# Stack transfers in six pieces and an earlier expert count, in a three-layer transformer block on one core

## The chip, the cores and the metric

The kernel runs on one core of a Trainium2 chip. The metric is the device time of one execution in microseconds; lower is better. TensorE does the matrix products, VectorE (DVE) and ScalarE (ACT) the elementwise work, GpSimd (POOL) elementwise work and indirect transfers, and SyncE (SP) issues most DMA transfers. Times inside an execution are microseconds from the start of its span.

## The reference

The input is x of shape (8, 512, 128): 8 batches of 512 tokens. Three layers follow each other, each adding to x:

```python
x = x + 0.5 * ffn(layernorm(x))     # first FFN layer, names f_...
x = x + attention(layernorm(x))     # attention layer with rotary embedding, names a_...
x = x + 0.5 * ffn(layernorm(x))     # second FFN layer, the same weights, names f_...
```

and `ffn` holds an attention of its own and a mixture of experts:

```python
x = x + softmax(q k^T / sqrt(8)) v @ Wo + bo        # 16 heads of 8, q, k, v = layernorm(x) @ Wqkv + bqkv
xt = layernorm(x)
probs = softmax(xt @ gate_w)                        # 8 experts
gate, expert = max(probs), argmax(probs)
moe = (gelu(xt @ W1[expert] + b1) @ W2[expert] + b2) * gate
res = gelu(xt @ rW1 + rb1) @ rW2 + rb2              # residual MLP, for all tokens
coef = softmax(xt @ coef_w + coef_b)
x = x + moe * coef[0] + res * coef[1]
```

## The kernel before

Every layer has its own blocks of code; a block begins when all engines have ended the one before it.

**Projection (`project`).** 16 items, n = 0 to 15, are the q and the k of the 8 batches in turn. Each is computed by TensorE and split into three bf16 parts (ScalarE, VectorE, GpSimd; `when_split` waits for the third). SP then stores the three parts to `q_dram` or `k_dram` (384 KB, L519), and behind every k also that batch's V (288 KB, L523). The parts stand in a ring of 6 slots (`SLOTS`), and ScalarE starts item n only when the store of item n - 6 has landed (`part_slot`; ScalarE's L592 in the FFN layers). V has a ring of 2 (`v_slot`; VectorE's L637). In the FFN layers an item takes about 1.67 us, in the attention layer about 3.1.

Batch 0's first half of the "stacks" is loaded from the same queue. `q_stack` and `k_stack` hold, for half the heads, six rows of parts per head, so that one bf16 matmul gives an fp32-like product. `load_parts` issues 12 loads for a half: for two groups m of heads three pieces of 3, 2 and 1 part slots, each one load of q (a part repeated over the slots, 96, 64 or 32 KB) and one of k. Before the change all 12 stand in SP's queue behind item 7's stores, after a wait for the stores of items 0 and 1:

```python
if n == SLOTS + 1:

    sp.wait_ge(stored[0], 16)
    sp.wait_ge(stored[1], 16)
    load_parts(k, sp, 0, 0, 0, loads[0])
```

**Attention (`attend`).** TensorE's first `score_queries` waits for all 12 loads (`loaded[0]`), its 17th (item 16 of 32) for the other half (`loaded[1]`), which SP issues (L685, L687) only when all of the projection's stores have landed. VectorE takes the maximum of each score tile (L974); before that it clears `ps_o` with two memsets (L959). Score tiles stand in a ring of 3. With 32 reductions a batch VectorE sets the pace of the first tiles.

**Mixture (`mixture`).** After the gate's logits VectorE works out the softmax, the chosen expert as a one-hot `pick` and its bf16 form `pick16` (L1393), and signals `picked`. TensorE's `count` multiplies `pick16` with two constant matrices (L1259, L1260) into `ps_l`: for each expert the tokens ahead of a token, and the totals. VectorE waits for `counted`, sums over tiles (L1397 to L1402), works out which expert each slot of 256 rows has and every token's position (to L1429), and signals `routed`. Then GpSimd scatters the 32 tiles of tokens to `sorted_dram` (L1499), SP fetches expert weights (L1195) and, when all scatters have landed, the sorted rows (L1199). Meanwhile TensorE runs the residual MLP of the 8 batches: `res_up(b)` is 4 fp32 matmuls that show as 8 instructions (L1242), `res_down(b, par)` 16 that show as 32 (L1251), with ScalarE's Gelu between (L1337) and VectorE's `add_res` behind (L1436 to L1448). TensorE's order is written out by hand:

```python
res_up(0)
res_up(1)
res_down(0, 0)
count()
res_up(2)
res_down(1, 1)
```

Then 23 slots follow: `turn` transposes the rows (L1284), VectorE copies the numbers of the rows and makes `feat` (L1460, L1461), `go_up` (L1297), Gelu (L1350), `go_down` (L1310), VectorE's bias add (L1469), and GpSimd scatters the results back (L1507).

Of the kernel before, what the change touches and what calls it, by code (L numbers as in the profile page):

```python
# [28 lines left out]
BATCH, SEQ, D = 8, 512, 128  # L29
HEADS, DH = 16, 8  # L30
# [10 lines left out]
PAIRS = HEADS // 2  # L41
ROW_TILE = 64
# [5 lines left out]
SLOTS = TOKENS // ROWS + EXPERTS - 1  # L48
# [409 lines left out]
def project(k, rope, loads, name, shared=None, when_moved=None, when_loaded=None):  # L458
# [5 lines left out]
    SLOTS = 6  # L464
    TURNS = 3
    LAG = 2
    with ExitStack() as ctx:  # L467
        def sb(n, shape, dt=F32):
            return ctx.enter_context(nc.sbuf_tensor(f"{name}_{n}", shape, dt))
# [23 lines left out]
        def by_vector(n):  # L493

            return rope and n % 2 == 1
# [14 lines left out]
        @block.sync  # L510
        def _(sp):
            if rope:
                for f in range(2):
                    for s in range(2):
                        sp.dma_start(table[f * P // 2:(f + 1) * P // 2, s],
                                     by_member(k.a["rope"][s])[f]).then_inc(t_loaded, 16)
            for n, (b, s) in enumerate(items):
                when_split(sp, n)
                sp.dma_start((k.q_dram, k.k_dram)[s][b].rearrange("i p t -> p i t"),  # L519
                             part[:, n % SLOTS]).then_inc(stored[n % SLOTS], 16)  # L520
                if s == 1:
                    sp.wait_ge(v_moved, b + 1)
                    sp.dma_start(k.v_dram[b], v_out[:, b % 2].rearrange("p t h w -> p (t h w)")  # L523
                                 ).then_inc(v_stored[b % 2], 16)
                if n == SLOTS + 1:

                    sp.wait_ge(stored[0], 16)
                    sp.wait_ge(stored[1], 16)
                    load_parts(k, sp, 0, 0, 0, loads[0])

        @block.tensor
        def _(pe):
# [39 lines left out]
        def _(act):  # L572
# [6 lines left out]
            for n, (b, s) in enumerate(items):  # L579
                part_slot(act, n)  # L580
                if rope:
                    if n >= LAG:
                        second_part(n - LAG)
                    act.wait_ge(whole, n + 1)
# [4 lines left out]
                else:  # L589
# [8 lines left out]
                    if n >= 1:  # L598
                        second_part(n - 1)
            for n in range(N - LAG if rope else N - 1, N):  # L600
                second_part(n)

        @block.vector
        def _(dve):
# [15 lines left out]
            for n, (b, s) in enumerate(items):  # L620
                if rope:
                    dve.wait_ge(projected, n + 1)
                    if n >= TURNS:
# [3 lines left out]
                                      ALU.mult).then_inc(taken, 1)  # L627
                    if n >= LAG:
                        rests(n - LAG)
                    if n > LAG and by_vector(n - LAG - 1):  # L630
                        third_part(dve, n - LAG - 1)
# [37 lines left out]


STACK_LOADS = 12


def load_parts(k, sp, b, par, half, sem):

    pairs = slice(half * PAIRS // 2, (half + 1) * PAIRS // 2)
    for m in range(2):
        def rows(slot, n):
            at = m * ROW_TILE + slot * DH
            return slice(at, at + n * DH)  # L680

        q, kk = (parts[b].rearrange("i (f m d p) t -> f m i d (p t)", f=2, m=2, d=DH)[half, m]
                 for parts in (k.q_dram, k.k_dram))
        for slot, n, i in ((0, 3, 0), (3, 2, 1), (5, 1, 2)):
            sp.dma_start(k.q_stack[par][rows(slot, n), pairs, :],  # L685
                         q[i].unsqueeze(0).to_broadcast([n, DH, PAIRS // 2 * SEQ])).then_inc(sem, 16)
            sp.dma_start(k.k_stack[par][rows(slot, n), pairs, :], kk[0:n]).then_inc(sem, 16)  # L687


def load_v(k, sp, b, par, sem):  # L690
# [3 lines left out]
def attend(k, loads, stores, w_out, w_groups, bias, dst, name, ps_o=None, follow=None):  # L694
# [27 lines left out]
    with ExitStack() as ctx:  # L722
# [89 lines left out]
        def _(sp):  # L812
# [4 lines left out]
            for r in range(BATCH + 1):  # L817
# [5 lines left out]
                if r < BATCH - 1:  # L823
                    sp.wait_ge(loaded[0], 16 * STACK_LOADS * (r + 1))
                    if r >= 1:
# [6 lines left out]
                if r < BATCH - 1:  # L832
                    sp.wait_ge(loaded[1], 16 * STACK_LOADS * (r + 1))
                    if r >= 1:
# [6 lines left out]
        def _(pe):  # L841
# [10 lines left out]
            def score_queries(r, n):  # L852

                pair, t = divmod(n, TPB)
                if n == 0:
                    pe.wait_ge(loaded[0], 16 * STACK_LOADS * (r + 1))
                if n == TILES_Q // 2:
                    pe.wait_ge(loaded[1], 16 * STACK_LOADS * (r + 1))
                await_ring("queries", r * UNITS + n)
# [234 lines left out]
def mixture(k, z, ps_l, first, out, name):  # L1094
# [16 lines left out]
    with ExitStack() as ctx:  # L1111
# [123 lines left out]
        @block.tensor  # L1235
        def _(pe):
            def res_up(b):

                for c in range(FC):
                    if not isinstance(b, int) or b >= 1:  # L1240
                        pe.wait_ge(r_gelu, FC * b - FC + c + 1)
                    pe.matmul(ps_h[:, c], w1_of(res, c), k.x_feat[:, bass.ds(b * SEQ, SEQ)],  # L1242
                              start=True, stop=True).then_inc(r_up, 1)

            def res_down(b, par):
                pe.wait_ge(r_gelu, FC * b + FC)
                if not isinstance(b, int) or b >= 2:
                    pe.wait_ge(r_added, TPB * b - TPB)
                for t in range(TPB):
                    for c in range(FC):  # L1250
                        last = pe.matmul(ps_y[:, par, t * P:(t + 1) * P], hidden[:, par, c, t * P:(t + 1) * P],  # L1251
                                         w2_of(res, c), start=(c == 0), stop=(c == FC - 1))
                last.then_inc(r_down, 1)

            def count():

                pe.wait_ge(picked, 1)
                every = pick16[:].rearrange("p t e -> p (t e)")
                pe.matmul(ps_l[:, 1, 0:TILES * E], k.before_ones[:], every, start=True, stop=True)  # L1259
                pe.matmul(ps_l[:, 1, TILES * E:], k.all_ones[:], every, start=True,  # L1260
                          stop=True).then_inc(counted, 1)

            res_up(0)
            res_up(1)
            res_down(0, 0)
            count()
            res_up(2)
            res_down(1, 1)
            with pe.Fori(1, BATCH // 2 - 1) as i:
                res_up(2 * i + 1)  # L1270
                res_down(2 * i, 0)
                res_up(2 * i + 2)
                res_down(2 * i + 1, 1)
            res_up(BATCH - 1)
            res_down(BATCH - 2, 0)
            res_down(BATCH - 1, 1)

            def turn(n, s):

                pe.wait_ge(rows_loaded[s], 16 * ((n - s) // STEP) + 16)  # L1280
                if not isinstance(n, int) or n >= 2:
                    pe.wait_ge(moved, n - 1)
                for r in range(R):
                    last = pe.transpose(ps_l[:, s % 2, r * P:(r + 1) * P], rows_in[:, s, r, 0:D],  # L1284
                                        k.ident[:])
                last.then_inc(turned, 1)

            def go_up(n, s):
                pe.wait_ge(w_loaded[s], 16 * ((n - s) // STEP) + 16)
                pe.wait_ge(moved, n + 1)  # L1290
                for c in range(FC):
                    if isinstance(n, int) and n < 2:
                        pe.wait_ge(r_gelu, FC * BATCH)
                    elif c % 2 == 0:
                        pe.wait_ge(gelu, FC * n - 2 * FC + c + 2)
                    at = FC * (s % 2) + c
                    last = pe.matmul(ps_h[:, at // 2, at % 2 * ROWS:(at % 2 + 1) * ROWS],  # L1297
                                     w1_of(weights[:, s], c), feat[:, s % 2, :], start=True, stop=True)
                    if c % 2 == 1:
                        last.then_inc(up, 1)  # L1300

            def go_down(n, s):
                pe.wait_ge(gelu, FC * n + FC)
                if isinstance(n, int) and n < 2:
                    pe.wait_ge(r_added, TPB * BATCH)
                else:
                    pe.wait_ge(out_moved, n - 1)
                for r in range(R):
                    for c in range(FC):
                        last = pe.matmul(ps_y[:, s % 2, r * P:(r + 1) * P],  # L1310
                                         hidden[:, s % 2, c, r * P:(r + 1) * P],
                                         w2_of(weights[:, s], c), start=(c == 0), stop=(c == FC - 1))
                last.then_inc(down, 1)

            def one(n, s):
                if not isinstance(n, int) or n + 1 < SLOTS:
                    turn(n + 1, (s + 1) % STEP)
                go_up(n, s)
                if not isinstance(n, int) or n >= 1:
                    go_down(n - 1, (s - 1) % STEP)  # L1320

            pe.wait_ge(routed, 3)
            turn(0, 0)
            over_slots(pe, one, 0)
            go_down(SLOTS - 1, (SLOTS - 1) % STEP)
# [324 lines left out]
```

## Time and profile before

| | |
|---|---|
| median of 3 runs | 1727.59 us (1725.81 to 1727.67) |
| profiled execution | 1727.23 us, its span 1725.4 us |
| mean granted TensorE clock | 0.909 |
| busy: PE | 1446.2 us (84%) |
| busy: DVE | 1304.1 us (76%) |
| busy: ACT | 1147.9 us (67%) |
| busy: POOL | 606.9 us (35%) |
| DMA | 151.07 MB, mean 88 GB/s |

PE is TensorE's matmuls, PEld its weight loads, SPq SP's issuing of transfers. The granted clock is a share of 2.4 GHz; the rows show 1.0 or 0.5 (1.2 GHz), and values between where it changes inside the window. The three layers lie at about 0 to 646, 646 to 1083 and 1083 to 1725 us.

### The profile page before, as it was taken

To read this page: it belongs to the slowest core of one execution; us is meant where nothing else is said; L and a number is where in the kernel's file an instruction comes from. 1 tells how busy PE (TensorE), PEld (TensorE's weight loads), DVE (VectorE), ACT (ScalarE), POOL (GpSimd) and SP (SyncE) were. 2 spreads that over 40 slices of the span, in tenths; PEclk is the share of its full clock that TensorE was granted. 3 is DMA by queue.
4 is the path that set the end of the run, shared out by engine and by line. 5 is a ranking of instruction groups with operands and counts; after the bars stand their busy time and mean duration, and the time that the engine had idled before them with its cause. 6 is when DMAs were issued, how large, how long until landed. Compare 5 with 4: busy or idle time off the path is not lost. (4 is left out here: it accounts for less than half of the span.)

```text
span 1725.4 us, 32559 instructions
## 1 busy us (share of the span) xinstructions
PE 1446.2 (84%) x12048; PEld 632.3 (37%) x12048; DVE 1304.1 (76%) x1950; ACT 1147.9 (67%) x1651; POOL 606.9 (35%) x913
## 2 busy tenths in 40 slices
PE   2579999999898947389999999458999999989894
PEld 1212222222777944112222223321222222367793
DVE  7499999996652237899999996749999999655222
ACT  5648898897332424368898896555898888743241
POOL 5532333332144544422323331253233333115453
PEclk9869999999698988779999999677999999969897
DMA  8622222211023741522222210062222221002475
GB/s 231 220 72 60 71 74 71 68 55 23 1 73 118 216 128 62 176 76 59 72 69 73 67 51 20 1 223 76 59 73 70 69 73 49 22 1 77 130 217 159
DMA packets 102457, 151.07 MB, mean 88 GB/s; under 512 B 23472, under 2 KB 71872, under 8 KB 101559
## 3 DMA queue, kind: packets, MB, share of 16 engines
q1 hardware_dynamic: 91178, 139.45, 26.3%
q0 software_dynamic: 11136, 9.72, 1.9%
q8 instruction: 90, 1.47, 0.4%
q14 instruction: 53, 0.43, 0.1%
HBM read 98.41 MB, written 51.26 MB: 87 GB/s over the span
## 5 line engine op out<-in xcount | busy, mean ns | idle before, releaser
L974 DVE TENSOR_REDUCE maxes<-f_att_ring 128x2 f32<-128x1024 f32 x512 | 605.6, 1219 | 27.5 <-PE f_att_ring L862 5.6
L1017 ACT ACTIVATE f_att_probs<-f_att_ring 128x1024 f32<-128x1024 f32 x512 | 518.8, 1025 | 64.2 <-PE f_att_ring L883 56.2
L903 PE MATMUL f_psl<-f_att_probs,v 128*9 128x256 f32 x4096 | 320.9, 386 | 3.5 <-DVE f_att_inverse L964 3.2
L974 DVE TENSOR_REDUCE maxes<-a_att_ring 128x2 f32<-128x1024 f32 x256 | 302.8, 1219 | 13.4 <-PE a_att_ring L862 2.4
L1017 ACT ACTIVATE a_att_probs<-a_att_ring 128x1024 f32<-128x1024 f32 x256 | 259.5, 1025 | 31.6 <-PE a_att_ring L883 27.7
L862 PE MATMUL f_att_ring<-k_stack,q_stack 48*128 48x512 bf16 x1024 | 207.2, 404 | 69.7 <-PEq L1535 35.7
L883 PE MATMUL f_att_ring<-q_stack,k_stack 51*128 51x512 bf16 x1024 | 203.4, 394 | 1.9 <-DVE maxes L974 1.9
L1350 ACT ACTIVATE f_moe_hidden<-f_moe_psh,f_moe_weights 128x256 f32<-128x256 f32 x184 | 76.9, 471 | 127.4 <-PE f_moe_psh L1297 126.6
L903 PE MATMUL a_att_ps_o<-a_att_probs,v 128*9 128x256 f32 x2048 | 160.0, 385 | 1.7 <-DVE a_att_inverse L964 1.6
L862 PE MATMUL a_att_ring<-k_stack,q_stack 48*128 48x512 bf16 x512 | 103.5, 403 | 36.4 <-PEq L467 19.4
L1507 POOL DMA_INDIRECT done_dram<-f_moe_rows_out,f_moe_row_token x92 | 90.5, 984 | 106.1 <-DVE f_moe_rows_out L1469 92.1
L883 PEld LDWEIGHTS f_att_ring<-q_stack,k_stack 51*128 51x128 bf16 x1024 | 49.2, 93 | 208.6 <-DVE maxes L974 109.8
L903 PEld LDWEIGHTS f_psl<-f_att_probs,v 128*9 128x9 f32 x4096 | 61.3, 88 | 144.5 <-issue 137.6
L862 PEld LDWEIGHTS f_att_ring<-k_stack,q_stack 48*128 48x128 bf16 x1024 | 50.6, 94 | 170.4 <-ACT f_att_probs L1017 90.7
L1035 POOL COPY f_att_m_thrice<-maxes 128x48 f32<-128x48 f32 x64 | 14.4, 224 | 265.5 <-DVE maxes L974 265.5
L883 PE MATMUL a_att_ring<-q_stack,k_stack 51*128 51x512 bf16 x512 | 101.7, 394 | 0.9 <-DVE maxes L974 0.9
L1297 PE MATMUL f_moe_psh<-f_moe_feat,f_moe_weights 128*128 128x256 f32 x368 | 92.1, 395 | 1.3 <-issue 1.1
L1310 PEld LDWEIGHTS f_moe_psy<-f_moe_weights,f_moe_hidden 128*128 128x128 f32 x736 | 89.1, 192 | 2.3
L1310 PE MATMUL f_moe_psy<-f_moe_weights,f_moe_hidden 128*128 128x128 f32 x736 | 89.3, 275 | 0.0
L1499 POOL DMA_INDIRECT sorted_dram<-f_z,f_moe_position x64 | 64.0, 1001 | 63.6 <-issue 41.2
L1052 POOL DMA_DIRECT2D q_stack<-f_att_m_part x128 | 76.7, 599 | 19.0 <-POOL f_att_m_part L1046 18.9
L1460 DVE COPY f_moe_row_token<-f_moe_rows_in 128x2 uint32<-128x2 uint32 x46 | 8.8, 191 | 95.4 <-DMA done_dram<-f_moe_rows_out,f_moe_row_token 71.6
(202 smaller groups left out, 1916.5 us busy)
## 6 DMA issues: line engine op xcount, KB each, us to landing
f_moe_weights<-in_mlp SPq DMA_DIRECT2D x46, 578.0 KB, 3.9
q_stack<-q_dram SPq DMA_DIRECT2D x96, 96.0 KB
k_stack<-k_dram SPq DMA_DIRECT2D x96, 96.0 KB
v<-v_dram SPq DMA_DIRECT2D x24, 288.0 KB, 6.5
q_dram<-f_proj_part SPq DMA_DIRECT2D x16, 384.0 KB, 3.3
k_dram<-f_proj_part SPq DMA_DIRECT2D x16, 384.0 KB, 3.1
q_stack<-q_dram SPq DMA_DIRECT2D x96, 64.0 KB
k_stack<-k_dram SPq DMA_DIRECT2D x96, 64.0 KB
```

Of the source, the lines that this page charges most:

```text
L862: last = pe.matmul(out[:, m], k.q_stack[r % 2][rows_of(m, MAX_ROW), pair, t * P:(t + 1) * P], k.k_stack[r % 2][rows_of(m, MAX_ROW), pair, ...
L883: last = pe.matmul(out[:, m], k.k_stack[b % 2][rows, pair, kt * P:(kt + 1) * P], k.q_stack[b % 2][rows, pair, :], start=True, stop=True)
L903: last = pe.matmul(ps_o[32 * g:32 * g + VW, j % 2, q], v_sb[b % 2][:, kt, 4 * j + g, :], probs[:, (8 * j + 2 * kt + g // 2) % PROBS, g % 2 ...
L974: dve.tensor_reduce(by_pair[:, quarter, :, c], ring_slot("queries", r * UNITS + w), AX.X, ALU.max).then_inc(q_maxed, 1)
L1017: act.activation(probs[:, v % PROBS], ring_slot("keys", b * UNITS + v), ACT.Exp, scale=SCALE).then_inc(exp_done, 1)
L1035: pool.tensor_copy(m_thrice[:].rearrange("p (m i c) -> p m i c", m=2, i=PARTS), maxes[:, quarter * HM:(quarter + 1) * HM].rearrange("p (m ...
L1052: pool.dma_start(k.q_stack[b % 2][at:at + PARTS, pairs, :], m_part[m * MR // 2:(m + 1) * MR // 2, quarter, :]).then_inc(m_loaded[quarter], 16)
L1297: last = pe.matmul(ps_h[:, at // 2, at % 2 * ROWS:(at % 2 + 1) * ROWS], w1_of(weights[:, s], c), feat[:, s % 2, :], start=True, stop=True)
L1310: last = pe.matmul(ps_y[:, s % 2, r * P:(r + 1) * P], hidden[:, s % 2, c, r * P:(r + 1) * P], w2_of(weights[:, s], c), start=(c == 0), sto ...
L1350: act.activation(hidden[:, s % 2, c, 0:ROWS], ps_h[:, at // 2, at % 2 * ROWS:(at % 2 + 1) * ROWS], ACT.Gelu, bias=b1_of(weights[:, s], c)) ...
L1499: pool.indirect_dma_start(sorted_dram, bass.IndirectOffsetOnAxis(position[:, t:t + 1], 0), z[:, t, :], None).then_inc(scattered, 16)
L1507: pool.indirect_dma_start(k.done_dram, bass.IndirectOffsetOnAxis(row_token[:, s, r:r + 1], 0), rows_out[:, s, r, :], None, bounds_check=TO ...
```

## The change

Two edits. In `project` the 12 loads of batch 0's first half no longer stand together behind item 7; two of them (one piece) follow the stores of each of items 8 to 13, and the wait for the stores of items 0 and 1 is ahead of the first. `load_parts`, which attention uses for all other halves, issues the same 12 loads in the same order as before. In `mixture`, in TensorE's order, `count()` moves from behind `res_down(0, 0)` to directly behind `res_up(0)`.

```diff
     SLOTS = 6
     TURNS = 3
     LAG = 2
+    EARLY = SLOTS + 2
...
-                if n == SLOTS + 1:
-
+                if n == EARLY:
                     sp.wait_ge(stored[0], 16)
                     sp.wait_ge(stored[1], 16)
-                    load_parts(k, sp, 0, 0, 0, loads[0])
+                if 0 <= n - EARLY < len(STACK_PIECES):
+                    load_piece(k, sp, 0, 0, 0, loads[0], STACK_PIECES[n - EARLY])
...
+STACK_PIECES = [(m, *slots) for m in range(2) for slots in ((0, 3, 0), (3, 2, 1), (5, 1, 2))]
+
+
+def load_piece(k, sp, b, par, half, sem, piece):
+
+    m, slot, n, i = piece
+    pairs = slice(half * PAIRS // 2, (half + 1) * PAIRS // 2)
+    at = m * ROW_TILE + slot * DH
+    rows = slice(at, at + n * DH)
+    q, kk = (parts[b].rearrange("i (f m d p) t -> f m i d (p t)", f=2, m=2, d=DH)[half, m]
+             for parts in (k.q_dram, k.k_dram))
+    sp.dma_start(k.q_stack[par][rows, pairs, :],
+                 q[i].unsqueeze(0).to_broadcast([n, DH, PAIRS // 2 * SEQ])).then_inc(sem, 16)
+    sp.dma_start(k.k_stack[par][rows, pairs, :], kk[0:n]).then_inc(sem, 16)
 
 
 def load_parts(k, sp, b, par, half, sem):
 
...
+    for piece in STACK_PIECES:
+        load_piece(k, sp, b, par, half, sem, piece)
...
             res_up(0)
+            count()
             res_up(1)
             res_down(0, 0)
-            count()
             res_up(2)
             res_down(1, 1)
```

## Rows read from the trace of the kernel before

**Rows 1.** Chain that ended last, second mixture: start us, us, what.
```profile
1564.97 1.11 POOL sorted_dram L1499
...
1607.91 1.98 DMA f_moe_rows_in<-sorted_dram
```

**Rows 2.** Timeline, second mixture's head: start, us, engine, line, names [idle before <-releaser].
```profile
1548.61 0.29 DVE L1393 CAST f_moe_pick<-f_moe_pick 128x256 bf16<-128x256 f32 x1
...
1548.99 0.69 ACT L1337 ACTIVATE f_moe_hidden<-f_moe_psh,res 128x512 f32<-128x512 f32 x1 [0.42 <-PE f_moe_psh L1242]
...
1555.68 0.10 PEld L1259 LDWEIGHTS f_psl<-f_moe_pick,before_ones 128*128 128x128 bf16 x1
...
1556.21 0.42 DVE L1397 COPY f_moe_scan<-f_psl 128x256 f32<-128x256 f32 x1 [7.31 <-PE f_psl L1260]
```

**Rows 3.** Timeline, first mixture's head.
```profile
473.73 0.29 DVE L1393 CAST f_moe_pick<-f_moe_pick 128x256 bf16<-128x256 f32 x1
...
481.17 0.42 DVE L1397 COPY f_moe_scan<-f_psl 128x256 f32<-128x256 f32 x1 [7.15 <-PE f_psl L1260]
```

**Rows 4.** Timeline, first FFN layer, end of projection and start of attention.
```profile
60.34 0.84 SPq L685 DMA_DIRECT2D q_stack<-q_dram  x1
...
67.82 0.39 SPq L519 DMA_DIRECT2D q_dram<-f_proj_part  x1
...
75.81 0.69 ACT L592 ACTIVATE f_proj_part<-f_proj_ps,b_qk 128x512 bf16<-128x512 f32 x1 [9.46 <-DMA q_dram<-f_proj_part]
...
83.89 1.46 PE L862 MATMUL f_att_ring<-k_stack,q_stack 48*128 48x512 bf16 x6 [17.57 <-PEq L1535]
...
84.97 7.94 DVE L974 TENSOR_REDUCE maxes<-f_att_ring 128x2 f32<-128x1024 f32 x7
...
86.26 0.72 SPq L685 DMA_DIRECT2D q_stack<-q_dram  x1
...
101.15 0.10 PEld L862 LDWEIGHTS f_att_ring<-k_stack,q_stack 48*128 48x128 bf16 x2 [1.29 <-DMA k_stack<-k_dram]
```

**Rows 5.** Windows there: us, engines' busy (PE, PEld, DVE, ACT, POOL), PEclk, DMA share, GB/s.
```profile
62.00:64.00 2.00, 2.00 (x11) 1.11 (x9) 1.56 (x3) 2.00 (x5) 1.59 (x2) 1.00 0.28 86
...
70.00:72.00 2.00, 0.00 (x0) 0.00 (x0) 0.00 (x0) 0.00 (x0) 0.00 (x0) 0.56 1.05 377
```

**Rows 6.** Timeline, second mixture, end of the residual and first slots.
```profile
1603.26 0.69 DVE L1448 SCALAR_TENSOR_TENSOR x_tok<-y_tok,x_tok  x1
...
1610.02 1.26 PE L1284 MATMUL f_psl<-ident,f_moe_rows_in 128*128 128x128 f32 x4 [8.05 <-DMA f_moe_rows_in<-sorted_dram]
...
1611.43 3.75 PE L1297 MATMUL f_moe_psh<-f_moe_feat,f_moe_weights 128*128 128x256 f32 x8
...
1619.67 1.89 PE L1297 MATMUL f_moe_psh<-f_moe_feat,f_moe_weights 128*128 128x256 f32 x8
...
1623.40 1.89 PE L1297 MATMUL f_moe_psh<-f_moe_feat,f_moe_weights 128*128 128x256 f32 x8
```

**Rows 7.** Windows where TensorE has just fallen idle, columns as in rows 5.
```profile
439.00:440.00 1.00, 0.17 (x2) 0.00 (x0) 1.00 (x6) 0.00 (x0) 0.00 (x0) 1.00 0.00 0
...
442.00:443.00 1.00, 0.00 (x0) 0.00 (x0) 0.99 (x2) 1.00 (x3) 1.00 (x3) 0.65 0.00 0
...
1606.00:1606.50 0.50, 0.00 (x0) 0.00 (x0) 0.00 (x0) 0.00 (x0) 0.50 (x1) 0.75 0.06 17
```

**Rows 8.** Timeline, attention layer and second FFN layer, the same places.
```profile
702.94 1.15 POOL L507 TENSOR_TENSOR a_proj_part<-a_proj_rest,a_proj_part 128x512 bf16<-128x512 f32 x1
...
726.42 1.46 PE L862 MATMUL a_att_ring<-k_stack,q_stack 48*128 48x512 bf16 x6 [19.38 <-PEq L467]
...
728.95 0.70 SPq L685 DMA_DIRECT2D q_stack<-q_dram  x1
...
1158.58 1.47 PE L862 MATMUL f_att_ring<-k_stack,q_stack 48*128 48x512 bf16 x6 [18.09 <-PEq L1535]
...
1160.63 0.72 SPq L685 DMA_DIRECT2D q_stack<-q_dram  x1
```

More of the change, by code:

```diff
@@ L671 @@
 STACK_LOADS = 12
-def load_parts(k, sp, b, par, half, sem):
[L676 to L687, printed above, removed]
+STACK_PIECES = [(m, *slots) for m in range(2) for slots in ((0, 3, 0), (3, 2, 1), (5, 1, 2))]
[9 more added lines that the diff above has]
+    sp.dma_start(k.k_stack[par][rows, pairs, :], kk[0:n]).then_inc(sem, 16)
+def load_parts(k, sp, b, par, half, sem):
+    for piece in STACK_PIECES:
+        load_piece(k, sp, b, par, half, sem, piece)
 def load_v(k, sp, b, par, sem):
```

## The prediction

> **What bounds the kernel now.** I read three things of the profile in this order. First the table of busy times: no engine is busy over 84% of the span, so the kernel is a row of stages and each has its own bound. Then the chain that ended last, inside the second mixture. It runs from VectorE's position arithmetic into 32 indirect scatters on GpSimd, then the first row fetch, and then the expert slots on TensorE [rows 1]. What starts the scatters earlier starts the slots earlier, until something else ends last. Third, the timeline at both places of the change.
>
> At the mixture's head VectorE finishes `pick16` at 1548.90 (1548.61 + 0.29). TensorE ends `res_up(0)` at about 1548.97: the Gelu of its last chunk starts at 1548.99 behind TensorE. The count's weight load comes only at 1555.68, because `res_up(1)` and `res_down(0, 0)` stand in front of it, and VectorE idles 7.31 us until 1556.21 [rows 2]. The first mixture is alike: the cast ends at 474.02, the scan starts at 481.17 [rows 3].
>
> At the projection SP issues twelve stack loads from 60.34 on, and the store of item 8 leaves at 67.82 instead of about 61. ScalarE idles 9.46 us until 75.81, when that store has landed [rows 4]. That looks like a stall to be had back. But attention's first scores start at 83.89 and SP finds all stores landed at 86.26 [rows 4], and the DMA columns say why: during the loads the mean busy share of 16 DMA engines is 0.28 at 86 GB/s, while the stores later run at 1.05 and 377 GB/s [rows 5]. The loads keep a few engines busy and leave the others idle; a store, spread over all, completes only behind them.
>
> **The count.** Nothing is added; two bf16 matmuls and a wait move ahead of 8 + 32 instructions. From the count's weight load to VectorE's scan it takes 0.53 us (1555.68 to 1556.21) [rows 2]. The wait now ends at the cast's end plus about 0.15 for the semaphore: 1549.05, so the scan starts at 1549.6, 6.6 us earlier. In the first mixture 474.02 + 0.15 + 0.53 = 474.7 against 481.17: 6.5 us. Sum 13.1. Queued behind the new wait is `res_up(1)`; it loses 0.1 to 0.3 us, and ScalarE's Gelus with it. SP's expert-weight fetches and GpSimd's scatters hang on the same arithmetic and move along, with nothing in front of them.
>
> Is the residual late next? Its TensorE work ends at 1601.97 and VectorE's part at 1603.95; the rows' transposes started at 1610.02, 8.05 us after TensorE fell idle [rows 6]. Moved by 6.6 they start at 1603.4. The residual ends before that on TensorE, 0.2 late included, and within 0.2 of where VectorE needs to be free. So the 6.6 goes through; I cost the collision at 0, at most 0.3 per mixture.
>
> **What the shorter gap gives back.** In the old gap the granted clock fell from 1.0 to 0.5 at about 1606.2, 4.2 us after the last matmul; the shortest such delay that I found is 3.1 us (last matmul at 439.17, fall in the slice from 442 to 443) [rows 7]. The new gap is 1.4 us, then two transposes, then a last 0.7 us wait for `feat`. So TensorE should stay at 2.4 GHz instead of restarting at 1.2. From the first expert's up projection to the third's it took 8.24 us (1611.43 to 1619.67), while a slot in the steady state takes 3.73 (1619.67 to 1623.40), of which the up projection is 1.89 [rows 6]. Warm, two ups and one down are 2 x 1.89 + 1.84 = 5.6, that is 2.6 less. The first mixture restarts alike, which I take from the second's rows. The bounds are 0 (the clock falls all the same) and 5.2; I take 5.1 in sum, as a gap of 1.4 is far from 3.1.
>
> **The stack loads.** The same 12 loads and 16 + 8 stores are issued, two loads behind each of items 8 to 13. The order in SP's queue changes, the work of the few busy DMA engines does not. Its size from rows: twelve loads by themselves take from 86.26 to 101.15, where TensorE goes on with item 16: 14.9 us [rows 4]. Eight stores of 384 KB at 377 GB/s are 8 x 1.04, four of V (288 KB) 4 x 0.78 [rows 5], together 11.4. Sum 26.3; measured from the first load to the landing of all stores 86.26 - 60.34 = 25.9. So these engines drain one queue without a gap, and any order ends near 86.3. In the new order the last stack piece has only the stores of items 14 and 15 and the last V store behind it, 2 x 1.04 + 0.78 = 2.9. `loaded[0]`, on which the first scores wait, is thus complete at 86.26 - 2.9 = 83.4, 0.5 before the 83.89 of now. The projection's engines finish some 7 us earlier, and then TensorE waits. For the second FFN layer 1160.63 - 2.9 = 1157.7 against 1158.58: 0.9 less [rows 8]. In the attention layer production is slower: item 8 is only ready at 704.09, and the few engines, which had their loads from 701.07 on, can now idle 0 to 3.0 us before it [rows 8]. I take 1.2, since the V store ahead still drains: 728.95 - 2.9 + 1.2 = 727.25 against 726.42, 0.8 more. A second small gain: VectorE's two memsets (about 1.0 us) stood in front of its first reduce at 84.97, 1.08 after the first matmul, where the scores were ready after some 0.65; now they are done while TensorE waits. That is 0.45 in each of three layers. Sum: -0.5 - 0.9 + 0.8 - 1.35 = -1.9. The second half of the loads still starts when all stores have landed and lands at 101.2; VectorE reaches item 16 at 84.97 + 16 x 1.13 = 103.1, so 1 us earlier still fits. Bounds for this part: all gaps closed with no engine in the way, -19 (7, 7 and 5 us); the last piece landing behind all stores, +3 per layer.
>
> The trace's few busy engines have a rule beside them. The Trainium skill (DMA: Bandwidth & Descriptors, the section on why a DMA increments its semaphore by 16) says a copy is split over the largest number of engines up to 16 that divides the slowest dimensions of both sides. By that rule the pieces with three, two and one parts run on 3, 2 and 8 engines, and the first two engines carry 4 x (32 + 32 + 4) = 272 KB of stack; at a sixteenth of 377 GB/s that is an estimate of 11.8 us before latency. It speaks against this half of the change, and the share of 0.28 agrees with it.
>
> **The sum.** The profiled execution took 1727.2 us (span 1725.4 and 1.8 around it), 0.4 under the median of the runs. -13.1 - 5.1 - 1.9 = -20.1: 1707.1.
>
> **Rivals.**
> (a) The clock falls in the short gap, or the transposes are too sparse to hold it. For it: the fall depends on what ran before, and a few transposes are little work. Against: the delays seen. Time 1727.2 - 13.1 - 1.9 = 1712.2.
> (b) The interleaving does free the projection: engines are shared better than the one-queue sum says, and attention starts with the projection's end. For it: the visible 9.46 us stall. Against: the sum closes within 0.4 us. Time 1727.2 - 18.2 - 19 = 1690.
> (c) The stack's last piece lands with or behind the last stores, as SP may itself be held up at issue while the few engines are full: +3 per layer instead of -1.9: 1727.2 - 18.2 + 9 = 1718.
> (d) Slower than before: mixed with stores, the loads drain worse, so the 26 us of every projection grow. The place is the wait for `loaded[0]` ahead of the first scores. It decides from 20 / 3 = 6.7 us per layer on, a drain slower by a quarter; at one half, 13 us per layer, the time is 1727.2 - 18.2 + 39 = 1748. Against: the same transfers mix with the stores behind them today.
> (e) That the count would not start earlier because `pick16` comes too late is excluded by the rows; that it delays the residual beyond the rows costs at most 0.3.
>
> **How the numbers follow.** Forecast 0.66, (a) 0.12, (b) 0.06, (c) 0.12, (d) 0.04. The predicted time is 1707. The forecast's own range is 1703 to 1711. The range of 8 in 10 reaches to (a) and towards (c) on the upper side and a partial (b) below: 1700 to 1716. A change under 0.2% (3.5 us) cannot be told from none in this kernel's runs. Faster holds for forecast, (a), (b) and (c): 0.95. Same 0.01, slower 0.04, from (d).
>
> **What would show it.** Count: VectorE's scan at 7 to 8 us after the first residual matmul in both mixtures, idle before it under 1 us. Clock: 1.00 from the residual through the first slots, and 5.6 us from first to third up projection. Stack: ScalarE's 9.5 us wait gone, and in its place TensorE waiting for `k_stack` or `q_stack` ahead of its first score; all stores landed within 1 us of now. The prediction is wrong if attention starts more than 2 us before or after its old distance from the projection's first store, or if the transposes still start at a clock of 0.5.

## The result, and the profile after

| | before | after |
|---|---|---|
| median | 1726.84 us (1725.81 to 1727.67, 4 runs) | 1710.19 us (1707.79 to 1711.23, 4 runs) |
| ratio | | 0.9901, 95% interval 0.9889 to 0.9913 |
| profiled execution, its span | 1727.23, 1725.4 us | 1707.79, 1706.0 us |
| mean granted clock | 0.909 | 0.915 |

Faster by 1.0% (16.6 us in the medians), where 20 us were forecast: 1710.19 us against 1707. The profiled execution of after is the fastest of its four; the other three spans are 1708.1 to 1709.4.

The busy times of the page of after. TensorE is busy 7 us less with the same number of instructions, at a higher mean clock:

```profile
PE 1439.1 (84%) x12048; PEld 630.3 (37%) x12048; DVE 1305.2 (77%) x1950; ACT 1147.8 (67%) x1651; POOL 604.7 (35%) x913
```

In the mixture, lines of after are 5 higher than before (L1397 is L1402, L1297 is L1302), L862 is L867 and L974 is L979; in the projection they are 1 higher (L592 is L593), and the stack loads L685 and L687 are L684 and L686.

**The count.** Timeline of after, second mixture's head, answering to [rows 2]:

```profile
1537.02 0.69 ACT L1342 ACTIVATE f_moe_hidden<-f_moe_psh,res 128x512 f32<-128x512 f32 x1 [0.28 <-PE f_moe_psh L1247]
...
1537.20 0.28 PE L1264 MATMUL f_psl<-f_moe_pick,before_ones 128*128 128x256 bf16 x1 [0.22 <-DVEq L1399]
...
1537.63 0.42 DVE L1402 COPY f_moe_scan<-f_psl 128x256 f32<-128x256 f32 x1 [0.54 <-PE f_psl L1265]
```

VectorE's idle time ahead of the scan is 0.54 us where it was 7.31, and TensorE pays 0.22 for it. Since each execution is shifted as a whole, I measure inside stages. From VectorE's first maximum over the gate's logits (L1373, now L1378) to the scan it took 13.68 us in the first mixture (467.49 to 481.17) and 13.84 in the second (1542.37 to 1556.21); now it is 7.08 in both (465.59 to 472.67, 1530.55 to 1537.63): 6.60 and 6.76 less.

**The clock.** First slots of after, in the first mixture and then in the second, answering to [rows 6]; then two windows of the second, with the columns of [rows 5]:

```profile
526.11 0.86 PE L1289 MATMUL f_psl<-ident,f_moe_rows_in 128*128 128x128 f32 x4 [0.85 <-DMA f_moe_rows_in<-sorted_dram]
...
527.86 1.97 PE L1302 MATMUL f_moe_psh<-f_moe_feat,f_moe_weights 128*128 128x256 f32 x8 [0.90 <-issue]
...
533.62 1.89 PE L1302 MATMUL f_moe_psh<-f_moe_feat,f_moe_weights 128*128 128x256 f32 x8
...
1592.16 0.89 PE L1289 MATMUL f_psl<-ident,f_moe_rows_in 128*128 128x128 f32 x4 [1.95 <-DMA f_moe_rows_in<-sorted_dram]
1593.33 2.98 PE L1302 MATMUL f_moe_psh<-f_moe_feat,f_moe_weights 128*128 128x256 f32 x8 [0.28 <-issue]
...
1600.76 1.89 PE L1302 MATMUL f_moe_psh<-f_moe_feat,f_moe_weights 128*128 128x256 f32 x8
```

```profile
1590.00:1591.00 1.00, 0.21 (x2) 0.02 (x1) 0.75 (x3) 0.00 (x0) 0.00 (x0) 1.00 0.00 0
...
1594.00:1595.00 1.00, 1.00 (x4) 0.80 (x4) 0.00 (x0) 0.30 (x1) 0.00 (x0) 0.57 0.91 305
```

TensorE's gap ahead of the transposes fell from 8 us to 0.85 and 1.95. In the first mixture the clock stays at 1.00, and from the first to the third up projection it takes 5.76 us where it was 8.23. In the second the transposes and the start of the first up projection still run at 1.00, and then the clock falls: 7.43 us where it was 8.24.

**The stack loads.** End of the projection and start of attention in the first FFN layer of after, answering to [rows 4]; then three windows of before and the same three of after:

```profile
70.00 0.69 ACT L593 ACTIVATE f_proj_part<-f_proj_ps,b_qk 128x512 bf16<-128x512 f32 x1 [0.21 <-DMA k_dram<-f_proj_part]
...
73.24 2.56 SPq L524 DMA_DIRECT2D v_dram<-f_proj_v_out  x1
...
76.42 0.69 DVE L638 TENSOR_TENSOR f_proj_v_out<-f_proj_psv,b_v 128x512 f32<-128x512 f32 x1 [3.21 <-DMA v_dram<-f_proj_v_out]
...
84.89 1.46 PE L867 MATMUL f_att_ring<-k_stack,q_stack 48*128 48x512 bf16 x6 [17.45 <-DMA k_stack<-k_dram]
...
85.54 4.62 DVE L979 TENSOR_REDUCE maxes<-f_att_ring 128x2 f32<-128x1024 f32 x4 [3.57 <-PE f_att_ring L867]
...
87.53 0.73 SPq L684 DMA_DIRECT2D q_stack<-q_dram  x1
```

```profile
62.00:68.00 6.00, 4.33 (x21) 2.30 (x19) 3.69 (x5) 4.35 (x8) 5.00 (x4) 1.00 0.24 81
68.00:76.00 8.00, 0.00 (x0) 0.00 (x0) 0.00 (x0) 0.19 (x1) 0.00 (x0) 0.64 0.94 331
76.00:84.00 8.00, 0.11 (x2) 0.14 (x4) 3.14 (x4) 3.97 (x7) 3.55 (x4) 0.50 0.55 193
```

```profile
62.00:68.00 6.00, 4.71 (x22) 2.76 (x22) 4.74 (x6) 5.29 (x11) 3.73 (x3) 1.00 0.81 283
68.00:76.00 8.00, 0.00 (x0) 0.00 (x0) 2.44 (x4) 4.28 (x8) 4.72 (x5) 0.74 0.72 261
76.00:84.00 8.00, 0.00 (x0) 0.00 (x0) 1.66 (x3) 0.00 (x0) 3.22 (x1) 0.50 0.59 214
```

ScalarE's 9.46 us wait is 0.21 and the transfers are evened out (0.81, 0.72, 0.59 instead of 0.24, 0.94, 0.55). Yet nothing ends sooner. The first score now waits for a stack load, and stands 36.36 us behind the projection's first store (48.53 to 84.89) where it stood 36.30 (47.59 to 83.89). VectorE's wait for a store of V is not gone but cut in two: 2.77 and 3.21 us, where it was one of 10.79 us before. SP's longest issues of V stores there take 2.56 and 2.01 us (1.89 before).

### The profile page after: what moved, and what is told of

The parts are those of the page before. It is cut to its first block and busy times, and to the rows that moved or that the text cites. A ratio compares the mean times of both kernels' runs of the same rounds, so it can differ in the third digit from the quotient of the medians.

```text
span 1706.0 us, 32559 instructions
## 1 busy us (share of the span) xinstructions
PE 1439.1 (84%) x12048; PEld 630.3 (37%) x12048; DVE 1305.2 (77%) x1950; ACT 1147.8 (67%) x1651; POOL 604.7 (35%) x913
## 5 line engine op out<-in xcount | busy, mean ns | idle before, releaser
L979 DVE TENSOR_REDUCE maxes<-f_att_ring 128x2 f32<-128x1024 f32 x512 | 605.8, 1220 | 32.2 <-PE f_att_ring L867 10.4
L979 DVE TENSOR_REDUCE maxes<-a_att_ring 128x2 f32<-128x1024 f32 x256 | 303.0, 1220 | 15.9 <-PE a_att_ring L867 4.9
L1022 ACT ACTIVATE a_att_probs<-a_att_ring 128x1024 f32<-128x1024 f32 x256 | 259.5, 1025 | 31.7 <-PE a_att_ring L888 27.8
L867 PE MATMUL f_att_ring<-k_stack,q_stack 48*128 48x512 bf16 x1024 | 206.2, 403 | 70.3 <-DMA k_stack<-k_dram 39.0
L867 PE MATMUL a_att_ring<-k_stack,q_stack 48*128 48x512 bf16 x512 | 103.3, 404 | 36.3 <-DMA k_stack<-k_dram 20.7
L867 PEld LDWEIGHTS f_att_ring<-k_stack,q_stack 48*128 48x128 bf16 x1024 | 50.3, 94 | 170.8 <-ACT f_att_probs L1022 90.7
L1302 PE MATMUL f_moe_psh<-f_moe_feat,f_moe_weights 128*128 128x256 f32 x368 | 89.1, 386 | 1.8 <-issue 1.8
L1342 ACT ACTIVATE f_moe_hidden<-f_moe_psh,res 128x512 f32<-128x512 f32 x64 | 43.8, 687 | 56.0 <-PE f_moe_psh L1247 56.0
```

The lines of the kernel that those rows point to most:

```text
L867: last = pe.matmul(out[:, m], k.q_stack[r % 2][rows_of(m, MAX_ROW), pair, t * P:(t + 1) * P], k.k_stack[r % 2][rows_of(m, MAX_ROW), pair, ...
L979: dve.tensor_reduce(by_pair[:, quarter, :, c], ring_slot("queries", r * UNITS + w), AX.X, ALU.max).then_inc(q_maxed, 1)
L1022: act.activation(probs[:, v % PROBS], ring_slot("keys", b * UNITS + v), ACT.Exp, scale=SCALE).then_inc(exp_done, 1)
L1342: act.activation(hidden[:, par, c, :], ps_h[:, c], ACT.Gelu, bias=b1_of(res, c)).then_inc(r_gelu, 1)
```

## The experiments

All ratios are to the kernel before; one minus the ratio, times about 1727, gives the differences in us.

**1. The change again.** No edit.

> The change as it is, timed again as the reference of this group. By the theory (count earlier by 6.5 us per mixture and on the chain, a warmer restart of the slots, stack pieces nearly neutral) 16 to 20 us less than before. A rival in which the stack pieces carry the gain expects the same time, but it then has to appear in the run with the pieces alone.

Measured: 1711.01 us, ratio 0.9908 [0.9889, 0.9927]: 16 us. The profiled execution (span 1709.4) kept its clock in both mixtures. Its second one:

```profile
1596.14 0.86 PE L1289 MATMUL f_psl<-ident,f_moe_rows_in 128*128 128x128 f32 x4 [2.04 <-DMA f_moe_rows_in<-sorted_dram]
1597.31 1.97 PE L1302 MATMUL f_moe_psh<-f_moe_feat,f_moe_weights 128*128 128x256 f32 x8 [0.31 <-issue]
```

The same program fell after a gap of 1.95 us in one execution and did not after 2.04 in another. So a single profile can't decide what the change does to the clock.

**2. Only the count moved.**

```diff
             res_up(0)
+            count()
             res_up(1)
             res_down(0, 0)
-            count()
```

> Only the count is moved, the stack loads stand in a block as before. Theory: 13.1 us from the earlier scatters and 2 to 5 us from TensorE's clock at the restart of the slots, so 15 to 18 us less than before. Rival (the clock falls in the short gap as well): 13 less. Rival (the stack pieces carry the gain): under 5 less.

Measured: 1712.41 us, 0.991 [0.9892, 0.9929]: 15.5 us, which can't be told from what the whole change brings. The scan comes 7.08 us after the first maximum; the first mixture kept its clock (5.75 us from first to third up projection), the second lost it (7.43).

**3. Only the pieces.** The diff of `project` and `load_piece` as in the change, the count where it was.

> Only the stack loads are in pieces, the count stands where it was. Theory (few DMA engines drain one queue whatever its order): 0 to 2 us less than before. Rival (the projection's 9.5 us stalls come back as time): 15 to 19 less. Rival (attention's long waits for stacks are worse than the stall): 3 to 9 more.

Measured: 1725.95 us, 0.9998 [0.9987, 1.0009]: 0.4 us, no difference. VectorE's first reduction of attention stands 36.98, 48.32 and 37.70 us behind the projection's first store in the three layers, where it stood 37.38, 48.47 and 37.50.

**4. The count one step later.** A dose between the two.

```diff
             res_up(0)
             res_up(1)
-            res_down(0, 0)
             count()
+            res_down(0, 0)
```

> A middle dose: against the kernel before, the count stands behind the second up projection, ahead of the first down projection; stack loads in a block. Theory: VectorE's scan starts about 3.4 us earlier per mixture instead of 6.6, and the scatters pass it on one to one: 6.8 less than before, and 0 to 3 more of gain where the gap (8.05 - 3.4 = 4.7 us) is too short for the clock to fall. Rival (the position of the count matters only when it stands ahead of both): 0 to 2 less.

Measured: 1718.5 us, 0.9954 [0.9935, 0.9972]: 8 us. The scan comes 10.13 and 10.34 us after the first maximum, 3.5 earlier than before, twice: 7.0. TensorE's gap is 4.08 and 4.72 us, the clock is at half again when the slots start, and the two mixtures take 6.96 and 8.33 us from first to third up projection. So what is beyond the count's own shift is small (about 1 us).

**5. One load for each part slot, batch 0's early pieces only.** This goes at the cause that the prediction named, a few busy DMA engines. From here to experiment 7 the count is in its new place. A load of three, two or one slots becomes three, two or one loads of 8 partitions and 32 KB: 24 instead of 12 loads, the same bytes. Attention's later loads stay.

```diff
+    if each:
+        for j in range(n):
+            one = slice(at + j * DH, at + (j + 1) * DH)
+            sp.dma_start(k.q_stack[par][one, pairs, :], q[i]).then_inc(sem, 16)
+            sp.dma_start(k.k_stack[par][one, pairs, :], kk[j]).then_inc(sem, 16)
+        return
```

> The changed kernel, with each of batch 0's early pieces issued as one load per part slot (24 loads of 32 KB and 8 partitions in place of 12 of 96, 64 and 32 KB); attention's own loads stay as they are. Theory: a load of three or two slots keeps only that many DMA engines busy, and the first engines' queue sets when the stacks and the stores land; spread over eight engines each, the same bytes cost these engines 96 KB in place of 272, some 8 us less, and attention's first scores start with the projection's end: 3 to 4 us earlier in each layer against its old distance, up to 7 where V's ring lets it; 10 to 18 us less than the changed kernel, 1693 to 1701. Rival (the bytes or the whole DMA bandwidth limit it): no change, 1711. Rival (SP's 24 issues cost more than they give): 3 to 9 more, 1714 to 1720.

Measured: 1699.75 us, 0.9838 [0.9821, 0.9856]: 28 us less than before, and by the ratios 11 to 12 less than the changed kernel (0.9901 and 0.9908). First score and landing of all stores in the first FFN layer, and the window of the early loads:

```profile
79.10 1.46 PE L873 MATMUL f_att_ring<-k_stack,q_stack 48*128 48x512 bf16 x6 [12.68 <-DMA k_stack<-k_dram]
...
81.63 0.85 SPq L690 DMA_DIRECT2D q_stack<-q_dram  x1
```

```profile
62.00:68.00 6.00, 4.42 (x22) 2.41 (x20) 4.27 (x5) 5.29 (x10) 3.89 (x4) 1.00 0.80 251
```

The distance from first store to first score, the measure that nothing of the mixture touches:

| | first FFN layer | attention layer | second FFN layer |
|---|---|---|---|
| before | 36.30 | 47.39 | 36.42 |
| the change | 36.36 | 47.19 | 36.51 |
| one load per slot, in pieces | 31.53 | 45.04 | 31.40 |
| one load per slot, all behind item 7 | 33.86 | 44.29 | 33.87 |

Against the change that is 4.8, 2.2 and 5.1, in sum 12.1, which is about the time gained.

**6. One load for each slot everywhere,** attention's loads too (`STACK_LOADS = 24`).

> As the run before, and attention's own stack loads are issued one per slot too (24 per half). Theory: the second half, for which TensorE waits at item 16, then arrives earlier too; 0 to 3 us less than the run before. Rival (twice as many issues in SP's queue delay the outputs' regrouping in attention): 2 to 10 more than the run before.

Measured: 1703.77 us, 0.9867 [0.9845, 0.9888], where 0 to 3 us less than experiment 5 were expected. The interval overlaps that of experiment 5, but the four runs (1701.54 to 1706.80) all lie above its five (1697.48 to 1701.52). Stage by stage, from the first to the last reduction of attention it took 318.5 us in the first FFN layer, against 316.8 in experiment 5, and 317.2 against 317.1 in the second; the attention layer took 440.24 against 440.31 from first store to first store. More engines are at work in attention's loads (a busy share of 0.61 from 90 to 110 us, against 0.31 in experiment 5), but the rate is not higher (92 against 102 GB/s), and TensorE gets a new wait:

```profile
102.59 0.61 PE L889 MATMUL f_att_ring<-q_stack,k_stack 51*128 51x512 bf16 x2 [2.33 <-DMA q_stack<-f_att_m_part]
```

So it shows no gain where no stores stand behind the loads. It may cost some us, by the times and by the first FFN layer, but one profiled execution that shows it in one layer of three doesn't settle that.

**7. One load for each slot, all 24 in a block behind item 7.** The old place, the new form.

```diff
-    EARLY = SLOTS + 2
+    EARLY = SLOTS + 1
...
-                if 0 <= n - EARLY < len(STACK_PIECES):
-                    load_piece(k, sp, 0, 0, 0, loads[0], STACK_PIECES[n - EARLY], each=True)
+                    for piece in STACK_PIECES:
+                        load_piece(k, sp, 0, 0, 0, loads[0], piece, each=True)
```

> The count moved and the early loads one per slot, but all in one block behind item 7, as before the change. Theory: with the engines shared, the order in the queue matters now: SP needs some 9 us to issue the block, the store of item 8 waits behind it, and ScalarE at item 14 for a few us; 2 to 5 us more per FFN layer than in pieces, in sum 4 to 12 more than the run with pieces. Rival (the order does not matter here either): the same time as with pieces.

Measured: 1704.56 us, 0.9865 [0.9847, 0.9884]. By the table the three layers gain 2.5, 2.9 and 2.6 us, in sum 8.0, over the change, with no piece between the stores. Experiment 2 has the same order and the large loads, and 1712.41 us: 7.8 us by the ratios for the form of the loads alone. Its last stack load and the store behind it, then ScalarE's wait for that store:

```profile
69.00 0.30 SPq L688 DMA_DIRECT2D k_stack<-k_dram  x1
69.34 0.39 SPq L520 DMA_DIRECT2D q_dram<-f_proj_part  x1
...
73.41 0.69 ACT L593 ACTIVATE f_proj_part<-f_proj_ps,b_qk 128x512 bf16<-128x512 f32 x1 [7.02 <-DMA q_dram<-f_proj_part]
```

A store behind 24 small loads lands in 4.1 us (69.34 to 73.41); behind the 12 large ones it took 8.0 (67.82 to 75.81, [rows 4]). And here the order does count: with pieces between the stores the first score comes 2.3 and 2.5 us sooner in the FFN layers, but 0.8 later in the attention layer.

**8. Useless matmuls in the gap, on the kernel before.** In both mixtures, ahead of the first transposes; their result is never read, and nothing else changes.

```diff
             pe.wait_ge(routed, 3)
+            for i in range(8):
+                pe.matmul(ps_l[:, 1], w1_of(res, i % FC), k.x_feat[:, 0:SEQ], start=True, stop=True)
             turn(0, 0)
```

> The kernel before, with 8 matmuls of 512 columns (about 6.9 us) of no use placed in the 8.05 us gap between the residual and the first transposes of both mixtures; nothing reads their output. Theory: they keep TensorE's clock at 2.4 GHz over the gap, and the first slots run in the steady pace: 5 us less than before, 1722. Rival (the first slots wait for rows, weights or Gelus, whatever the clock): no change, 1727.

Measured: 1723.69 us, 0.9979 [0.9967, 0.999]: 3.6 us less, by the interval 1.7 to 5.7. TensorE's idle time is 0.87 and 0.93 us, the clock holds, and the first two up projections of the second mixture take 1.97 and 1.89 us where they took 3.75 and 2.43:

```profile
1609.60 1.97 PE L1297 MATMUL f_moe_psh<-f_moe_feat,f_moe_weights 128*128 128x256 f32 x8 [0.27 <-issue]
...
1611.62 1.89 PE L1297 MATMUL f_moe_psh<-f_moe_feat,f_moe_weights 128*128 128x256 f32 x8
```

From first to third it is 5.75 us in both mixtures, 2.5 less in each. But the first mixture's 2.5 do not last. Measured from the first maximum, TensorE's first transposes of the attention layer's layernorm come 2.56 us sooner (184.27 instead of 186.83), the first store of its projection only 0.63 (210.91 instead of 211.54). The next clock rise is why, and it is seen alike in the changed kernel. First window and matmul are of before, then those of after:

```profile
664.00:665.00 1.00, 0.55 (x4) 0.31 (x2) 0.42 (x1) 0.56 (x1) 0.00 (x0) 0.92 0.00 0
```

```profile
665.88 1.10 PE L542 MATMUL a_proj_ps<-x_feat,a_qk 128*128 128x512 f32 x2 [1.33 <-PEq L234]
```

```profile
658.00:659.00 1.00, 1.00 (x3) 0.45 (x2) 0.00 (x0) 0.00 (x0) 0.00 (x0) 0.56 0.76 213
```

```profile
655.96 2.05 PE L543 MATMUL a_proj_ps<-x_feat,a_qk 128*128 128x512 f32 x2 [1.33 <-PEq L234]
```

Before, the clock rose at about 664.1, ahead of the projection; now at about 658.9, 2.9 us into it, and its first pair of matmuls takes 2.05 us instead of 1.10. The stage started earlier and the clock rose too late for it. In experiment 8 the rise is 3.5 us into the projection, and from the projection's first matmul to its first store it takes 14.84 us where it was 13.15 before. Experiment 9 below shows that this is no price of the filler: there the rise came 1.6 us ahead of the projection, and the same stretch takes 13.17.

**9 and 10. Three useless matmuls in the short gap,** on the kernel of experiment 5 and on the changed kernel; the edit is that of 8 with `range(3)`.

> The version with one load per slot for batch 0's early pieces, with three useless 512-column matmuls behind the residual in both mixtures (1.35 us at 0.45 each; their result is never read, nothing else of the computation changes). In that version the clock fell in both mixtures: first to third up projection took 7.44 us where the kernel with eight useless matmuls has 5.75. If the fall hangs on TensorE's idle time of 1.0 and 1.65 us ahead of the first transposes: clock 1.00 through the first slots, 5.75 us in both, that is 3.4 less, minus 0.4 by which 1.35 us of filler overruns the first mixture's gap of 0.98: 3.0 us faster than without the filler, about 1697 (0.982). If the fall comes of something in the slots themselves (sparse transposes, the wait for the transposed rows): it falls all the same and the time is that of the version without the filler or 0.4 more.

> The changed kernel with the same three useless matmuls (never read). There the first mixture kept its clock of 1.00 and the second lost it: 7.43 us from first to third up projection. If the gap is the cause: 5.75 in both, 1.7 less in the second, 0.5 more in the first (1.35 against a gap of 0.85): 1.2 us faster than the changed kernel, about 1709 (0.990), which is within the noise of the times, so the granted clock in the profile decides. If the gap is not the cause: the second mixture's slots start at 1.00 and fall behind the first transposes as before, and the time is 0 to 0.5 us longer than the changed kernel's.

Measured: 1698.78 us, 0.9835 [0.982, 0.9849], and 1711.56 us, 0.99 [0.9884, 0.9916]: no difference from the same kernels without them. The first mixture of the second one:

```profile
527.53 2.74 PE L1329 MATMUL f_psl<-x_feat,res 128*128 128x512 f32 x6
530.11 0.60 PE L1289 MATMUL f_psl<-ident,f_moe_rows_in 128*128 128x128 f32 x4
531.25 1.10 PE L1302 MATMUL f_moe_psh<-f_moe_feat,f_moe_weights 128*128 128x256 f32 x4 [0.54 <-issue]
```

I had mis-sized the filler: an fp32 matmul of 512 columns shows as two instructions of 0.45 us, so three take 2.74 us and not 1.35. They overrun the gap. The clock holds in all four mixtures (5.75 us from first to third up projection), and what that gives, the late transposes take back in large part: in the changed kernel they start 62.07 us after the first maximum in both mixtures, where it was 60.52 and 61.61. The third up projection comes 0.9 us later in the first mixture (which had kept its clock without the filler) and 1.2 sooner in the second; in experiment 9 it comes 0.7 and 1.0 us sooner than in experiment 5.

## Why the prediction was right, and where its sizes were off

**The count: right.** Forecast 6.5 and 6.6 us from scan to scan, measured 6.60 and 6.76, and the edit alone gives 15.5 of 16 us. The wait costs TensorE 0.22 us. The residual was not late: TensorE's gap is still positive. The first transposes came 6.83 us sooner in the first mixture and 6.04 in the second, where the last scatter took 3.49 us to land instead of 2.29 (3.38 and 3.54 in experiments 1 and 2); from the chain of waits of after:

```profile
1586.57 3.49 DMA sorted_dram<-f_z,f_moe_position
1590.08 1.95 DMA f_moe_rows_in<-sorted_dram
```

**The clock: the direction right, the term mis-sized.** "So TensorE should stay at 2.4 GHz", 5.1 us, was the step that held only in part. Of 12 mixtures of the six profiled executions that have the count in its new place and no filler, 4 kept the clock and 8 lost it; rival (a) is what happens in the others. The gap's length does not sort them: 0.83, 0.98 and 1.01 us lost it, 2.04 kept it. What does sort them stays open. And I had valued a kept clock at 2.6 us in each mixture as if it stayed. It is 2.5 by the third up projection, but in the first mixture 1.9 of it was gone again at the attention layer's projection in the profiled execution of the filled kernel. With both clocks kept the whole run gained 3.6 us (experiment 8); its interval of 1.7 to 5.7 doesn't exclude 5.1, but the stages of its profiled execution add up to less: 0.5 us from the first mixture's first maximum to the second FFN layer's first store, and 2.8 from the second mixture's to the end. A mixture that loses its clock still has 7.43 us from first to third up projection where it was 8.23 (7.32 in one), a gain of 0.8 that rival (a) put at nothing.

**The stack: mechanism right, size off.** Forecast -1.9 us, measured -0.4 with an interval of about 2 on either side. ScalarE's wait goes, TensorE's wait for the stacks comes, and the last piece landed 2.64 us ahead of all stores (84.89 to 87.53; forecast 2.9). But the parts of the term don't show: the first reduction moved by -0.37, -0.63 and -0.34 us against the projection's first store, where -0.95, +0.35 and -1.35 were forecast, and these differ from execution to execution as much (-0.10, -0.25 and 0.00 in experiment 1). Rival (b) was refuted by the change itself and by experiment 3: the visible 9.46 us were not there to be had. Rivals (c) and (d) did not occur.

**The reason for the stack's small worth: borne out.** The prediction's reason was that few engines carry the loads, and that their queue sets the end. No trace here shows which engine carried what; what shows is the mean busy share and the times. Giving the loads more engines moved the first score by 4.8, 2.2 and 5.1 us; changing only the order of the 12 large loads moved it by 0.06 to 0.20. By the windows of experiment 7 the block of 24 small loads has a busy share of 0.55 at 107 GB/s from 62 to 68 us, the 12 large ones 0.24 at 81 GB/s: more engines, not much more bandwidth, as SP itself issues one 32 KB load every 0.34 us, which by itself is 96 GB/s. What is gained, as I read it, is that no engine is left with a backlog for the stores: the store behind the small loads landed in 4.1 us instead of 8.0. The Trainium skill (DMA: Bandwidth & Descriptors, the section on why a DMA increments its semaphore by 16) has a copy split over the largest number of engines up to 16 that divides the slowest dimensions of both sides, which is 8 for each small load. By that rule the large loads leave a backlog on the few engines in any order, and the runs agree: with them the order moved nothing, and with the small ones it moved 2.3 and 2.5 us in the FFN layers.

**The sum.** Forecast -20.1, measured -16.6 in the medians and -19.4 in the profiled spans. The latter is partly luck, and it can be named. From attention's first reduction to the mixture's first maximum it took 382.52 us in the first FFN layer before and 380.05 after, and 382.71 and 380.02 in the second: 5.2 us that no edit explains, as experiment 1 has 382.29 and 382.74 with the same program. They come in two places, and both are the clock. It rose sooner in attention's first tiles (in the slice from 112 to 113 us, against 114 to 115 before), and from the first to the last reduction of attention that gave 1.0 and 1.2 us. Experiment 2, without the pieces, has the rise at 112 to 113 too:

```profile
112.00:113.00 1.00, 1.00 (x12) 0.13 (x8) 0.52 (x1) 0.95 (x1) 0.00 (x0) 0.62 0.36 97
```

The other 1.5 us in each layer lie between attention's last reduction and the mixture's first maximum. Before, the clock fell there for some 3 us in the midst of work; after, it did not. The same window of before and of after:

```profile
412.00:414.00 2.00, 2.00 (x18) 0.34 (x12) 0.00 (x0) 1.57 (x2) 0.00 (x0) 0.50 0.09 16
```

```profile
412.00:414.00 2.00, 2.00 (x20) 0.52 (x13) 0.00 (x0) 1.99 (x3) 0.00 (x0) 1.00 0.07 13
```

Over the 24 FFN layers of all twelve profiled executions this sorts without exception: the stretch took 64.95 to 65.13 us in the 19 that have this fall, and 63.54 to 63.63 in the 5 that don't (both of after, and the first ones of experiments 2, 4 and 6).

Experiment 1, with spans 16.0 us apart, is the fairer account: -0.4 before the first store, -0.3 to the first mixture, -7.2 from there to the second FFN layer's first store, 0.0 to the second mixture, and -8.1 from there to the end. The -7.2 would be about 9 by the earlier transposes and the kept clock; 1.7 of it went where the clock rose 3.5 us into the attention layer's projection, as in experiment 8.

## What to carry to other kernels

Take the longest wait in a stage as a question, not as a price: ask which resource the waited-for transfer stood behind, and whether the edit takes work from that resource or only changes the order in front of it. Transfers to few partitions can hold up large ones behind them; splitting them into more loads, each spread over more DMA engines, gave 11 to 12 us here on top of the change, where the order of the large ones gave nothing. What a kept clock gives is to be read at the start of the next stage and from several executions: 1.9 of the 2.5 us seen in the first mixture's slots of experiment 8 were gone one stage later.

The fastest kernels of this study are those of experiments 5 and 9, 1699.75 and 1698.78 us, which can't be told apart; 5 is the simpler.

## What the runs showed of the hardware

- The granted clock is not fixed by the program. One and the same kernel had its second mixture's first slots at 1.00 in one execution and at 0.50 in another, with gaps of 2.04 and 1.95 us ahead; and its clock rose in attention's first tiles of the first layer 27.8 or 29.8 us after the first score. With the short fall at attention's end (about 1.5 us where it came), such differences made 5.2 us between two profiled executions.
- With TensorE kept busy until at most 0.93 us before the transposes, all six mixtures of the three filled kernels held 1.00.
- SP issued stack loads of 32 KB to 8 partitions in a row every 0.34 us (experiment 7); one of 96 KB took 0.70 to 0.84. V stores of 288 KB, 0.5 us to issue early in the projection, took up to 2.56 us among the stack loads (changed kernel) and 1.89 behind them (before).
- A store of 384 KB issued behind twelve stack loads of 96, 64 and 32 KB landed in 8.0 us; behind the same bytes in 24 loads of 32 KB it landed in 4.1.
